# x turned by VectorE in blocks of 32x32 and kept turned in DRAM, y held in four PSUM banks, dst indices turned once

**Profile.** How to read it: one execution, slowest core, us unless ns; L and a number is a source line. 1 busy time by engine, 2 the same in 40 slices (tenths; PEclk the granted TensorE clock), 3 DMA queues, 4 the chain that set the end, 5 groups by cost and what they waited for, 6 DMA issues and landing times. The chain is left out here.

```text
span 1061.1 us, 17150 instructions
## 1 busy us (share of the span) xinstructions
PE 1040.3 (98%) x5104; PEld 866.1 (82%) x5104; DVE 819.7 (77%) x1474; ACT 703.4 (66%) x1229; POOL 548.2 (52%) x722
## 2 busy tenths in 40 slices
PE   7999999999999999999999999999999999999996
PEld 6788888888888888888787888888888888888885
DVE  4786767676758585858765988898888888888887
ACT  3655455555555555554656878787878787888876
POOL 5321243232323232310143878786968787877787
PEclk9999999999999999999999999999999999999999
DMA  7799733232323222333356455554655555545322
GB/s 221 201 369 371 254 71 71 51 68 54 65 59 60 59 59 59 59 63 96 99 88 195 165 158 163 156 180 149 185 153 164 159 177 165 172 161 174 126 72 81
DMA packets 75361, 144.59 MB, mean 136 GB/s; under 512 B 8960, under 2 KB 11133, under 8 KB 75197
## 3 DMA queue, kind: packets, MB, share of 16 engines
q1 hardware_dynamic: 63162, 112.65, 33.0%
q0 software_dynamic: 12160, 31.46, 14.4%
HBM read 91.36 MB, written 52.72 MB: 136 GB/s over the span
## 5 line engine op out<-in xcount | busy, mean ns | idle before, releaser
L508 POOL DMA_INDIRECT pre_table<-agg,add_now x36 | 61.5, 1708 | 225.1 <-PE ps L741 110.7
L298 PE MATMUL ps<-w_hi,ut_hi 128*128 128x512 f32 x316 | 130.0, 411 | 0.1
L298 PE MATMUL ps<-ft_hi,w_hi 128*128 128x500 f32 x320 | 126.3, 395 | 1.1 <-DVE ft_lo L1455 1.1
L298 PE MATMUL ps<-xt_hi,w3a_hi 128*128 128x512 f32 (+1 forms) x320 | 124.4, 389 | 1.0 <-DVE xt_lo L1643 0.9
L299 PE MATMUL ps<-ft_lo,w_hi 128*128 128x500 f32 x320 | 125.0, 391 | 0.0
L300 PE MATMUL ps<-ft_hi,w_lo 128*128 128x500 f32 x320 | 124.8, 390 | 0.0
L300 PE MATMUL ps<-xt_hi,w3a_lo 128*128 128x512 f32 (+1 forms) x320 | 123.7, 386 | 0.0
L299 PE MATMUL ps<-w_lo,ut_hi 128*128 128x512 f32 x316 | 123.2, 390 | 0.0
L300 PE MATMUL ps<-w_hi,ut_lo 128*128 128x512 f32 x316 | 123.1, 390 | 0.0
L299 PE MATMUL ps<-xt_lo,w3a_hi 128*128 128x512 f32 (+1 forms) x320 | 123.1, 385 | 0.0
L578 POOL TENSOR_TENSOR x_again<-x_again,beta_row 128x512 f32<-128x512 f32 (+1 forms) x79 | 119.6, 1521 | 0.2
(11 more groups left out here) (149 smaller groups left out, 2801.4 us busy)
## 6 DMA issues: line engine op xcount, KB each, us to landing
pre_table<-b_row SPq DMA_DIRECT2D x20, 1024.0 KB, 5.7
x_row<-in_x SPq DMA_DIRECT2D x78, 256.0 KB, 3.9
x_again<-in_x SPq DMA_DIRECT2D x78, 256.0 KB, 2.8
pre_row<-pre_table SPq DMA_DIRECT2D x78, 256.0 KB, 4.0
out_rows<-o_row SPq DMA_DIRECT2D x78, 256.0 KB, 2.9
w_in<-in_L_gnn_W SPq DMA_DIRECT2D x5, 1024.0 KB, 7.1
ea_all<-in_edge_attr SPq DMA_DIRECT2D x1, 1125.0 KB
w3b_in<-in_L_gnn_W SPq DMA_DIRECT2D x1, 1024.0 KB, 26.6
```

The costliest lines, as they stand in the source:

```text
L298: pe.matmul(out_, lhs[0], rhs[0], start=first, stop=False)
L508: pool.indirect_dma_start(out=pre, out_offset=bass.IndirectOffsetOnAxis(ap=add_now[:, j:j + 1], axis=0), in_=agg[:, j, :], in_offset=None, ...
```

**Starting point.**

| | before |
|---|---|
| time, median of 3 runs | 1063.81 us (1062.18 to 1067.29) |
| the profiled execution | 1062.88 us, span 1061.1 us |
| PE busy over the span | 1040.3 us (98%) |
| DVE / ACT / POOL busy | 819.7 (77%) / 703.4 (66%) / 548.2 us (52%) |
| edge stage, 200 to 300 us: PE / DVE / ACT / POOL busy of 100 us | 99.91 / 68.93 / 52.67 / 32.30 |
| node stage, 800 to 900 us: PE / DVE / ACT / POOL busy of 100 us | 100.00 / 88.47 / 82.12 / 77.74 |
| 55 to 100 us: PE / DVE busy of 45 us, bytes moved | 44.56 / 34.76, 373 GB/s |

**Reference program.**

```python
def mish(x):
    return x * jnp.tanh(jax.nn.softplus(x))
src, dst = (edge_index[0], edge_index[1])
edge_feat = jnp.concatenate([x[src], x[dst], edge_attr], axis=-1)
h = mish(edge_feat @ W1 + b1)
messages = mish(h @ W2 + b2)
agg = jax.ops.segment_sum(messages, dst, num_segments=x.shape[0])
u = mish(jnp.concatenate([x, agg], axis=-1) @ W3 + b3)
out = u @ W4 + b4
y = x + out
mu = jnp.mean(y, axis=-1, keepdims=True)
var = jnp.mean(jnp.square(y - mu), axis=-1, keepdims=True)
return (y - mu) * jax.lax.rsqrt(var + LN_EPS) * gamma + beta
# around it: x = _layernorm(x + _L0_gnn_ref(x, ...))
```

**Patch.** During edge groups 1 to 8, VectorE turns x in 63 units of 160 nodes, 32x32 block by block (`turn_unit`, eight units in a group); SyncE loads the units and stores them to a DRAM table `x_table`. The node stage loads x already turned, and the transposes of `turn_x` on PE are gone; rows of W3a are loaded in the matching order. The residual y stays in PSUM, in four banks instead of two, until the second residual. The dst indices are turned by one PE transpose, stored to DRAM and broadcast back by DMA for each group, in place of four PE transposes in each group. The edge attributes, before loaded whole, are loaded one group at a time into one buffer (`ea_row`). The diff, cut to its core:

```diff
+    SQ = 32
+    UB = 5
+    UN = UB * SQ
+    UNITS = -(-N // UN)
+    PER = 8
+    assert PER * (NG - 2) >= UNITS and P % SQ == 0 and PER % 4 == 0
...
+    x_table = nc.dram_tensor("x_table", (P, KC, UNITS * UN), F32).ap()
+    dst_rows = nc.dram_tensor("dst_rows", (ET, LE), F32).ap()
...
+    x_block = place("x_block", [P, 4, UB, P], F32, at_rows)
+    x_turned = place("x_turned", [P, 2, KC, UN], F32, at_rows + 4 * UB * P * 4)
...
+    ea_row = place("ea_row", [P, GT, D], F32, at_ea)
...
-        if isinstance(a, int) and a + k in (0, 1):
-            return BLOCK + 2 + a + k
-        if isinstance(a, int) and a + k >= SUMMED:
-            return (ROWS + 1, ROWS, TURN, TURN + 1, BLOCK + 2, BLOCK + 3)[a + k - SUMMED]
-        return ROWS + k % 2
+        if isinstance(a, int) and a + k >= NT - 3:
+            return (BLOCK + 2, BLOCK + 3, BLOCK)[a + k - NT + 3]
+        return (TURN, TURN + 1, ROWS, ROWS + 1)[k % 4]
...
-            sp.dma_start(ea_all[0:LE, 0:GT], ea_rows[:, 0:GT]).then_inc(loaded_ea_first, 16)
+
+            def load_ea(g):
+                if g > 0:
+                    sp.wait_ge(ea_cat_ready, g)
+                sp.dma_start(ea_row[0:LE], ea_rows[:, g * GT:(g + 1) * GT]).then_inc(loaded_ea, 16)
+
+            load_ea(0)
...
-            sp.dma_start(ea_all[0:LE, GT:ET], ea_rows[:, GT:ET]).then_inc(loaded_ea_rest, 16)
+            load_ea(1)
             sp.dma_start(w3b_in, W3[H:2 * H, :].rearrange("(c p) n -> p c n", p=P)).then_inc(loaded_w3b, 16)
             sp.dma_start(b3_row, row(b3)).then_inc(loaded_b3, 16)
             sp.wait_ge(loaded_b3, 16)
+            def load_dst(g):
+                if g > 0:
+                    sp.wait_ge(same_ready, g)
+                lanes = dst_rows[g * GT:(g + 1) * GT, :].rearrange("(a j) p -> a (j p)", a=1)
+                sp.dma_start(dst_row[0:LE, :], lanes.to_broadcast([LE, GT * LE])).then_inc(dst_row_in, 16)
+
             for i in range(PIECES):
+                if i == 2:
+                    sp.wait_ge(dst_copied, 1)
+                    sp.dma_start(dst_rows, dst_turned[0:ET, :]).then_inc(dst_stored, 16)
+                    sp.wait_ge(dst_stored, 16)
+                    load_dst(0)
                 t, n = i * PIECE, min(PIECE, PT - i * PIECE)
                 if i >= 2:
                     sp.wait_ge(table_set[i % 2], 16 * (i // 2))
                 sp.dma_start(pre[t * P:(t + n) * P, :].rearrange("(n p) d -> p n d", p=P),
                              b3_row.rearrange("p (a d) -> p a d", a=1).to_broadcast([P, n, H])
                              ).then_inc(table_set[i % 2], 16)
+
+            def load_unit(u):
+                if u >= 4:
+                    sp.wait_ge(unit_turned, u - 3)
+                full, rest = divmod(min(UN, N - u * UN), SQ)
+                for jj in range(KC):
+                    lanes, cols = slice(jj * SQ, (jj + 1) * SQ), slice(jj * P, (jj + 1) * P)
+                    sp.dma_start(x_block[lanes, u % 4, 0:full, :],
+                                 x[u * UN:u * UN + full * SQ, cols].rearrange("(i b) e -> b i e", b=SQ)).then_inc(block_in[u % 4], 16)
+                    if rest:
+                        sp.dma_start(x_block[jj * SQ:jj * SQ + rest, u % 4, full, :],
+                                     x[u * UN + full * SQ:N, cols]).then_inc(block_in[u % 4], 16)
+
+            def store_unit(u):
+                sp.wait_ge(unit_turned, u + 1)
+                sp.dma_start(x_table[:, :, u * UN:(u + 1) * UN], x_turned[:, u % 2]).then_inc(unit_stored[u % 2], 16)
+
+            load_ea(2)
+            for i in range(2):
+                sp.wait_ge(table_set[i], 16 * len(range(i, PIECES, 2)))
+            for u in range(4):
+                load_unit(u)
+            for g in range(1, NG - 1):
+                load_dst(g)
+                if g + 2 < NG:
+                    load_ea(g + 2)
+                for u in range(PER * (g - 1), min(PER * g, UNITS)):
+                    store_unit(u)
+                    if u + 4 < UNITS:
+                        load_unit(u + 4)
...
             def load_x(a, b, k):
+                w, t = width(a, k), a + k // KC * KC
+                cols = slice(t * P, t * P + w) if isinstance(t, int) else bass.ds(t * P, w)
                 if past(a + k - RING + 1):
-                    sp.wait_ge(turned_node, a + k - RING + 1)
-                sp.dma_start(x_row[0:nodes(a, k), k % RING, :], x[rows_of(a, k), :]).then_inc(x_in[k % RING], 16)
+                    sp.wait_ge(xt_split, a + k - RING + 1)
+                sp.dma_start(x_row[:, k % RING, 0:w], x_table[:, k % KC, cols]).then_inc(x_in[k % RING], 16)
...
-            def turn_dst(g):
-
-                pe.wait_ge(dst_sum_ready, g + 1)
-                pe.wait_ge(ft_split, XC * (g + 2))
-                for j in range(GT):
-                    t = pe.transpose(ps[0:LE, TURN + 1, j * LE:(j + 1) * LE],
-                                     dst_sum[0:LE, j:j + 1].to_broadcast([LE, LE]), ident[0:LE, 0:LE])
-                t.then_inc(turned_dst, 1)
+            def turn_dst():
+
+                pe.wait_ge(dst_float, 2)
+                pe.transpose(ps[0:ET, ROWS + 1, 0:LE], dst_f[0:LE, :], ident[0:LE, 0:LE]).then_inc(turned_dst, 1)
...
-            def turn_x(a, b, k):
-                pe.wait_ge(x_in[k % RING], 16 * (b * (UNROLL // RING) + k // RING + 1))
-                if past(a + k - 1):
-                    pe.wait_ge(xt_split, a + k - 1)
-                if isinstance(a, int) and a + k == 0:
-                    pe.wait_ge(same_last_ready, GT)
-                if isinstance(a, int) and a + k == 1:
-                    pe.wait_ge(same_ready, NG - 1)
-                for c in range(KC):
-                    t = pe.transpose(ps[:, TURN + k % 2, c * P:(c + 1) * P],
-                                     x_row[:, k % RING, c * P:(c + 1) * P], ident)
-                t.then_inc(turned_node, 1)
...
-                elif isinstance(a, int) and a + k >= SUMMED + 2:
-                    pe.wait_ge(xt_split, NT)
-                elif past(a + k - 3):
-                    pe.wait_ge(y_ready, a + k - 1)
+                elif past(a + k - 3) and not (isinstance(a, int) and a + k >= NT - 3):
+                    pe.wait_ge(w_ready, a + k - 3)
...
-                if live(a, n + 9, NT):
-                    turn_x(a, b, n + 9)
...
+                c, par, w = k % KC, k // KC % 2, width(a, k)
+                act.wait_ge(x_in[k % RING], 16 * (b * (UNROLL // RING) + k // RING + 1))
+                if c == 0 and past(a + k - RING):
                     act.wait_ge(w3_done, a + k - RING)
-                act.activation(xt[0][:, par, :, j * P:j * P + m],
-                               ps[:, TURN + k % 2, :].rearrange("p (c n) -> p c n", n=P)[:, :, 0:m],
-                               ACT.Copy).then_inc(xt_hi_ready, 1)
+                elif c == 0:
+                    act.wait_ge(block_done, NB * (NG - 1) + KC)
+                act.activation(xt[0][:, par, c, 0:w], x_row[:, k % RING, 0:w], ACT.Copy).then_inc(xt_hi_ready, 1)
...
-                rows = ea_all[0:LE, bass.ds(g * GT, GT), :]
+                rows = ea_row[0:LE]
+                dve.wait_ge(loaded_ea, 16 * (g + 1))
                 if past(g):
                     dve.wait_ge(turned_ea, g)
...
-                dve.wait_ge(turned_dst, g + 1)
+                dve.wait_ge(dst_row_in, 16 * (g + 1))
+                dve.wait_ge(dst_sum_ready, g + 1)
                 if past(GT * g):
                     dve.wait_ge(sum_done, GT * g)
                 for j in range(GT):
-                    dve.tensor_scalar(same[0:LE, j, 0:LE], ps[0:LE, TURN + 1, j * LE:(j + 1) * LE],
+                    dve.tensor_scalar(same[0:LE, j, 0:LE], dst_row[0:LE, j * LE:(j + 1) * LE],
...
+            def turn_unit(g, i):
+
+                u = PER * (g - 1) + i
+                last = isinstance(u, int) and u >= UNITS - 1
+                if last and u >= UNITS:
+                    return
+                blocks = -(-(N - u * UN) // SQ) if last else UB
+                dve.wait_ge(block_in[i % 4], 16 * KC * (PER // 4 * (g - 1) + i // 4 + 1 + last))
+                if past(PER // 2 * (g - 1) + i // 2):
+                    dve.wait_ge(unit_stored[i % 2], 16 * (PER // 2 * (g - 1) + i // 2))
+                dve.transpose(x_turned[:, i % 2, :, 0:blocks * SQ].rearrange("p c (i b) -> p c i b", b=SQ),
+                              x_block[:, i % 4, 0:blocks, :].rearrange("p i (c a) -> p c i a", a=SQ)).then_inc(unit_turned, 1)
+
...
                 ea_split(g + 1)
                 mish_blocks(g, 0, before_last=before_last)
                 ft_lo(g + 1, 1)
+                turn_unit(g, 0)
                 z_lo(g - 1, 1)
                 ft_lo(g + 1, 2)
                 ft_lo(g + 1, 3)
+                turn_unit(g, 1)
+                turn_unit(g, 2)
                 z_lo(g - 1, 2)
                 ft_lo(g + 1, 4)
                 ft_lo(g + 1, 5)
+                turn_unit(g, 3)
+                turn_unit(g, 4)
```

(134 more changed lines are left out.)

1 line of the change is left out of this document (removed).

**Predicted.** PE was taken to bound the kernel: 1063.8 - 34.8 (node transposes) - 4 (dst transposes) + 40 (stop at the start) + 2 (clock) = 1067 us, no change by the 0.5% bound; range 1050 to 1083 us.

**Outcome.** New time over old: 1.0394, so slower.

The changed kernel takes 1104.84 us (median of 4 runs, 1103.04 to 1110.89) against 1063.08 us for the kernel before in the same comparison: 1.0394 times the time, 95% interval 1.0374 to 1.0415, slower by 41.8 us.

The account below looks back on a forecast made before the run.

Parts of the forecast that it names:

- what bounds it: Node and edge stages: PE is busy 100 and 99.9 of 100 us, so work that leaves PE is gained unless it waits.
- the gain: Transposes leaving PE: 34.8 us over 79 node tiles, 4 us for the dst transposes of the groups.
- the stop at the start: Group 1: DVE waits some 45 us for group 2's edge attributes, issued behind the table; PE goes on 40 us late.
- the 63 turns fit into DVE's idle time of the edge stage: Edge stage: 63 turns on DVE, about 0.85 us each, fit into its idle time, adding nothing to the sum.
- the landing: Group 2's edge attributes in place at about 121 us, after the table's last piece, issued at 117.2 us before.
- The clock: Start of the edge stage: 2 us added for a clock that falls while PE idles.
- the dst transposes: Edge groups: the four dst transposes of a group leave PE, gaining 9 x 0.44 = 4 us.
- a rival of 2 us a group: Eight edge groups: turns and their loads hold up PE 2 us each, 1083 us; slower by over 0.5% had chance 0.37.

**Why the prediction was wrong.**

The forecast was 1067 us, no change, with 1050 to 1083 us; the kernel took 1104.84 us. The reading of what bounds it, the gain and the stop at the start were about right. The step that failed is the sentence that the 63 turns fit into DVE's idle time of the edge stage. Two things made the kernel slower: the stop at the start, which the forecast had (31.2 us came back without it), and the turns waiting for their stores ahead of work that PE needed, which it had not (33.7 us came back with the turns moved apart).

- **PE bounds the kernel, so what leaves it is gained.** Right. A node step went from 6.33 to 5.93 us (forecast: 5.89), and the node stage from 510.7 to 482.5 us. The edge stage, too, lost some 6 us of PE's work (PE's busy time up to the first W3 matmul, counted at full clock), so of the forecast gain of 38.8 us about 34 were there. With the stops taken away (and 56 of the 63 units turned) the kernel took 1037.58 us against 1065.38 for the kernel before in that comparison, and 1031.24 us in its profiled execution.

- **The stop at the start.** Right, and 5 us too long: DVE stood 40.4 us for the edge attributes of group 2, which SyncE issues behind the 21 pieces of the table, and PE stood 35.3 us (forecast: 40). From the attributes' landing to the first z_lo DVE took 14.1 us (forecast: 14). What was off is the landing: the table's first piece is now issued at 34.9 us and not at 49.7, and the last at 109.0 us and not at 117.2. Loading the attributes earlier and turning nothing in group 1 (56 units instead of 63) took the time to 1073.64 us, 31.2 us less. A second small load behind the table, the dst row of group 1, then kept DVE for 13.1 us; it had been hidden behind the first stop, and I had not seen it.

- **The turns in DVE's idle time.** Wrong, and the main cause of the miss. Each turn took 0.836 us, as estimated (0.85). But idle time was counted over the whole stage, and the turns stand in one place of it: seven of a group's eight go around the z tiles, five of them ahead of a z_lo, and PE takes 4.3 us for a z tile (125 edges through W3b) with its transposes and sum (from 95.41 to 99.71 us in the kernel before). A turned block has two buffers, so a turn can only follow when the store of the turn before the last has landed: about 0.84 us for a turn and 4.7 us from the store's issue to its landing make 5.5 us, longer than a z tile. That alone was not enough: with most of the loads of x blocks left out, and the turns where the change put them, the kernel took 1067.61 us, and PE's later waits were 1.5 us. With the loads, the four that SyncE issues between two stores, 2.1 to 4.4 us, push the next store back, and stores land late, up to 10.3 us after their issue where it is at most 6.0 us without the loads; that run takes away both, so their shares stay open. DVE's own work for PE, z_lo, waits in program order behind such a turn. SyncE's timeline in the changed kernel shows a store issued at 195.86 us (start us, length us), behind the loads; its turn had ended at 193.93 us:

```profile
193.58 2.24 SPq L425 DMA_DIRECT2D x_block<-in_x  x4
195.86 0.54 SPq L433 DMA_DIRECT2D x_table<-x_turned  x1
```

  DVE's timeline shows the turn that waited for that store, and the z_lo behind it (start us, length us, instruction, idle time before it and what ended it):

```profile
206.15 0.85 DVE L1551 STREAM_TRANSPOSE x_turned<-x_block 128x640 f32<-128x640 f32 x1 [6.55 <-DMA x_table<-x_turned]
206.92 0.65 DVE L1513 TENSOR_TENSOR z_lo<-ps,z_hi 125x512 fp32r<-125x512 f32 x1
```

  The matmul that needs it, in PE's timeline of the same kernel:

```profile
207.63 0.79 PE L892 MATMUL ps<-z_hi,same 125*125 125x512 f32 x1 [6.36 <-DVE z_lo L1513]
```

  There were seven such waits, in groups 1 to 7, 24.4 us in all. An eighth wait for a z_lo, 2.1 us at 588 us, makes the 26.5 us; it stands in the last group, which has no turns, behind DVE's work on that group. With the turns moved apart, one in each mish block (the activation of 128 columns) and nothing else changed, the kernel took 1071.19 us, 33.7 us less: PE was busy for 99.9 of 100 us again, on a DVE that was busier than before (82 of 100 us). So it was neither DVE's load nor the number of turns, but where they stood and that they waited for stores there.

- **The clock.** Two us were set for it, behind the stop at the start. It cost those 2 us there, but it fell behind seven of the eight later waits too. In all about 17 us were lost to a clock at half speed (1.2 instead of 2.4 GHz) while PE had work, some 15 of them behind the later waits. With the turns moved apart PE's waits for z_lo shrank from 61.8 to 41.7 us, by 20.1, while the time of the profiled execution fell by 38.3 (1110.89 to 1072.57): some 13 us of the rest are clock, for from 100 us on about 17 us were lost to it with the turns in one place and about 4 with the turns apart. The wait of 6.36 us above is in the first of these stretches of the changed kernel (us, PE, PEld, DVE, ACT, POOL busy, granted clock, DMA share, GB/s):

```profile
200.00:210.00 10.00, 3.65 (x14) 2.72 (x13) 3.34 (x5) 1.04 (x2) 2.01 (x3) 0.81 0.99 252
210.00:220.00 10.00, 10.00 (x40) 8.21 (x39) 8.46 (x14) 5.74 (x10) 5.51 (x5) 0.85 1.06 257
220.00:230.00 10.00, 10.00 (x46) 8.30 (x45) 8.92 (x20) 4.25 (x7) 0.18 (x1) 1.00 0.49 119
```

  PE works without a gap from 210 us on, but starts 40 matmuls where it starts 46 at full clock. The Trainium skill, page "TensorE: Matmul & The Clock Gate", section "HAM oscillation — how this bites in real kernels", tells of a kernel whose wait for a DMA in every round lets the clock fall in every round, so that the next one starts cold; the trace agrees, but for one of the eight waits, with 0.81 to 0.98 in the five stretches of 100 us from 100 to 600 us and, where the turns stand apart, 1.00 from 200 to 500 us.

- **The account.** Start 35.3, later waits for z_lo 26.5, other short waits of PE about 3 more than before, clock about 17: 82 us. Against it stand the dst transposes (4 us, not measured by themselves) and six tiles of node transposes that used to run ahead of the first W3 matmul (2.6 us). That makes about 75 of the 76 us by which the edge stage grew. The node stage gave back 28, and 76 - 28 is the 48 us by which the span grew. The forecast had the 40 for the start and the 39 of the gain, and for the turns only a rival of 2 us a group, 1083 us; in seven of the eight groups it was 3.5 us of waiting, as a mean, and some 1.7 us of clock behind it.

**What to carry to other kernels.**

When work is moved to an engine that is idle a third of the time, don't compare busy shares: ask for each piece what it waits for, what stands behind it in program order, and whether its buffers turn over faster than the pieces come. Pieces that wait for a DMA round trip belong far apart and away from the few instructions that the bounding engine needs next. And when a bulk transfer goes first in an engine's order of issue, list every small load that now stands behind it: the second one shows only when the first has been moved.

**What was not expected of the hardware.**

The clock of an otherwise full PE went down behind waits of 1.8 to 6.4 us, and this cost over half as much again as the later waits themselves (some 15 us beside 26.5). It did not happen behind every one. Two stretches of the changed kernel with a wait of 1.8 us (at 380 us) and of 1.9 us (at 494 us):

```profile
360.00:388.00 28.00, 26.15 (x124) 20.98 (x123) 17.67 (x27) 10.82 (x20) 9.86 (x10) 0.94 0.79 197
475.00:502.00 27.00, 25.06 (x126) 20.12 (x125) 16.68 (x25) 10.24 (x21) 9.89 (x10) 1.00 0.84 208
```

The clock fell in the first and not in the second; what told them apart is open.

The second residual on DVE became faster when it read y from PSUM. The page of the kernel before has it at a mean of 1198 ns, with y and x both in SBUF; after, with x still in SBUF, the instructions that write `w_row` show (min/median/max ns, first and last start us):

```profile
L1761 DVE SCALAR_TENSOR_TENSOR w_row<-ps,rstd,x_again x79: 737/743/752, 663.2 to 1103.8; 128x512 f32<-128x512 f32 x78, 16x512 f32<-16x512 f32 x1
```

GpSimd's addition into x, which runs beside it, went from a mean of 1521 to 1307 ns. The lines of GpSimd's and DVE's instructions in the page before, and of GpSimd's in the page after (busy us and mean ns behind the bar):

```profile
L578 POOL TENSOR_TENSOR x_again<-x_again,beta_row 128x512 f32<-128x512 f32 (+1 forms) x79 | 119.6, 1521 | 0.2
L1704 DVE SCALAR_TENSOR_TENSOR w_row<-y_row,rstd,x_again 128x512 f32<-128x512 f32 x73 | 87.4, 1198 | 28.3 <-POOL rstd L593 27.0
...
L649 POOL TENSOR_TENSOR x_again<-x_again,beta_row 128x512 f32<-128x512 f32 (+1 forms) x79 | 102.7, 1307 | 0.2
```

That both became faster at once points to the two engines hindering each other in SBUF before; no run tried it. It did not set the time, since PE bounds the node stage in both kernels.

A store of 320 KB by the hardware queue took at least 2.9 us from its issue to its landing in the changed kernel, and 4.7 us as a median. Without the loads beside it the median was 4.5 us, and with the loads but the turns moved apart 3.5 us: the bunch of stores counted for more than the loads, in the median though not in the worst case (10.3, 6.0 and 7.6 us). The Trainium skill, page "DMA: Bandwidth & Descriptors", section "Anatomy of one DMA — SWDGE (gpsimd) path", says of the other kind of queue that a fixed cost of about 2 us is mostly the wait for the confirmed write; a fixed part of that size would agree with the 2.9 us, but no run here splits it.
